# Attention times V in two column groups of 64 on TensorE, beside dense products in four of 32

## What was changed

The loop over the columns of V takes steps of 64 in place of 32: two matmuls for each block of keys instead of four, one for each head. Dense products, scores, denominators, transposes and the order of all steps stay as they are.

```diff
-                    for r in range(0, 128, 32):
+                    for r in range(0, 128, 64):
                         o = 1024 * (k % NP) + 512 * (r // 64)
-                        mi = nc.tensor.matmul(out=PVb[r:r + 32, q0:SPW],
-                                              lhsT=Vt[:, D * j + 128 * t + r:D * j + 128 * t + r + 32],
+                        mi = nc.tensor.matmul(out=PVb[r:r + 64, q0:SPW],
+                                              lhsT=Vt[:, D * j + 128 * t + r:D * j + 128 * t + r + 64],
                                               rhs=P[:, o:o + n], start=j == 0, stop=j == 4 * c + 3)
```

## The program it belongs to

```python
# per sequence: x is 2048 x 1024, 16 heads of 64
q, k, v = proj_heads(x, Wq), proj_heads(x, Wk), proj_heads(x, Wv)
attn = softmax(q @ k.T / 8 + causal_mask)
x = layernorm(x + concat_heads(attn @ v) @ Wo.T)
prev = x shifted by one row (zeros first)
xr, xk = mu_r * x + (1 - mu_r) * prev, mu_k * x + (1 - mu_k) * prev
out = sigmoid(xr @ W_r) * (square(relu(xk @ W_k)) @ W_v)
x = layernorm(x + out)
```

## Baseline

| | before |
|---|---|
| median of 3 runs | 1232.67 us (1230.85 to 1251.9) |
| the profiled execution | 1232.39 us, span 1231.1 us |
| TensorE (PE) busy | 1176.1 us, 96% of the span, 19056 matmuls |
| TensorE weight loads (PEld) | 581.2 us, 47%, over the matmuls |
| VectorE (DVE) | 758.4 us, 62% |
| ScalarE (ACT) | 718.9 us, 58% |
| GpSimd (POOL) | 384.1 us, 31% |
| granted clock of TensorE | 0.99 of full speed, mean of the span |

### Profiler output for the unedited kernel

One profiled execution on the slowest core, in us unless ns is written; L12 is line 12 of the kernel. 1 busy time (PEld: TensorE's weight loads), 2 busy tenths in 40 slices (PEclk: granted clock), 3 DMA queues, 4 the chain that ended last, 5 costly groups with the idle time before them and its releaser, 6 DMA issues.

```text
span 1231.1 us, 46589 instructions; the slowest of 8 cores (1220.4 to 1231.1 us)
## 1 busy us (share of the span) xinstructions
PE 1176.1 (96%) x19056; PEld 581.2 (47%) x19056; DVE 758.4 (62%) x1088; ACT 718.9 (58%) x983; POOL 384.1 (31%) x472
## 2 busy tenths in 40 slices
PE   7989999999999999999999999999998999989996
PEld 2455544444444443445655555544444444434453
DVE  2012368566795767852658275655768477686887
ACT  2345667666678776863335544667767677667221
POOL 4000316411264111542117411452116402274152
PEclk9999999999999999999999999999999999989998
DMA  9978568956322257043685537462460425722303
GB/s 203 156 238 229 122 168 193 192 177 234 123 101 81 89 187 219 26 142 116 195 259 191 148 110 236 151 186 84 155 211 31 147 88 201 264 79 88 138 2 137
DMA packets 42688, 187.66 MB, mean 152 GB/s; under 512 B 6392, under 2 KB 7024, under 8 KB 27376
## 3 DMA queue, kind: packets, MB, share of 16 engines
q0 software_dynamic: 18432, 115.35, 31.8%
q1 hardware_dynamic: 24048, 69.32, 18.1%
HBM read 173.91 MB, written 31.72 MB: 167 GB/s over the span
## 4 chain that ended last, share of the span: by engine, by line
PE 84%; DMA 6%; issue 4%; DVE 2%; POOL 2%; ACT 1%; SPq 0%; DVEq 0%; POOLq 0%; ACTq 0%
PE DB L927 53%; PE S L999 11%; PE PVb L1051 11%; PE S L927 6%; PE DB L1034 2%; PE DB L983 2%; DMA x<-x 1%; DMA y<-x 1%; DMA ring<-wscr 1%; DMA Vt<-wq 1%; DMA ring<-wk 1%; ACT P L1133 1%; DMA rscr<-rec 1%; DVE xk L1276 0%; POOL QO L1402 0%
## 5 line engine op out<-in xcount | busy, mean ns | idle before, releaser
L1133 ACT ACTIVATE P<-S 128x1024 bf16<-128x1024 f32 (+3 forms) x640 | 538.1, 897 | 138.6 <-PE S L999 137.1
L927 PE MATMUL DB<-xT,ring 128*32 128x512 bf16 (+1 forms) x3304 | 208.6, 380 | 9.2 <-DVE xT L1296 6.5
L999 PE MATMUL S<-QO,Kt 64*128 64x512 bf16 (+3 forms) x1280 | 178.7, 351 | 10.3 <-ACT P L1133 8.7
L1051 PE MATMUL PVb<-P,Vt 128*32 128x512 bf16 (+3 forms) x2560 | 177.9, 355 | 1.0 <-DVE P L1185 0.5
L1402 POOL TENSOR_TENSOR QO<-u_s,rb 128x512 bf16<-128x512 f32 x63 | 86.1, 1368 | 282.5 <-DMA rb<-rscr 279.7
L1336 POOL DMA_DIRECT2D ring<-wscr x88 | 51.2, 582 | 328.5 <-PE DB L927 262.3
L927 PEld LDWEIGHTS DB<-xT,ring 128*32 128x32 bf16 (+1 forms) x3304 | 110.0, 97 | 79.8 <-issue 15.8
L1212 DVE TENSOR_TENSOR psum<-psum,P 128x2048 bf16<-128x2048 bf16 x96 | 124.9, 1301 | 35.1 <-ACT P L1133 33.9
L1185 DVE TENSOR_TENSOR P<-P,tri_s 128x512 bf16<-128x512 bf16 x128 | 64.0, 501 | 96.6 <-ACT P L1133 96.4
L927 PE MATMUL DB<-ring,QO 128*32 128x512 bf16 (+1 forms) x1808 | 112.3, 382 | 4.7 <-DVE x L1235 3.0
L927 PE MATMUL DB<-xk,ring 128*32 128x512 bf16 (+1 forms) x1824 | 111.6, 380 | 4.2 <-DVE xk L1276 1.9
(11 more groups left out here) (149 smaller groups left out, 1401.0 us busy)
## 6 DMA issues: line engine op xcount, KB each, us to landing
ring<-wscr POOLq DMA_DIRECT2D x88, 1024.0 KB, 6.5
rb<-rscr SPq DMA_DIRECT2D x126, 128.0 KB, 4.0
x<-x SPq DMA_DIRECT2D x28, 512.0 KB, 6.9
y<-x SPq DMA_DIRECT2D x28, 512.0 KB, 5.6
wscr<-ring SPq DMA_DIRECT2D x12, 1024.0 KB, 7.1
xT<-xt POOLq DMA_DIRECT2D x6, 1024.0 KB, 11.8
Vt<-wq SPq DMA_DIRECT2D x4, 512.0 KB, 10.3
Vt<-xt SPq DMA_DIRECT2D x4, 512.0 KB, 11.5
```

Source lines behind the costliest of these rows:

```text
L927: mi = nc.tensor.matmul(out=out[r:r + w], lhsT=lhs[:, r:r + w], rhs=rhs, start=(cch == 0), stop=(cch == NCH - 1))
L999: mi = nc.tensor.matmul(out=S[k % 2][:, 512 * hh:512 * hh + n], lhsT=Kt[r, T * t + 128 * j:T * t + 128 * j + 128], rhs=QO[g % 2][r, SPW * ...
L1051: mi = nc.tensor.matmul(out=PVb[r:r + 32, q0:SPW], lhsT=Vt[:, D * j + 128 * t + r:D * j + 128 * t + r + 32], rhs=P[:, o:o + n], start=j == ...
L1133: nc.scalar.activation(out=P[:, p0:p0 + 1024].rearrange("p (h w) -> p h w", w=512)[:, :, 0:n], in_=S[k % 2][:].rearrange("p (h w) -> p h w ...
```

## Timing with the edit

Run time went up by 1.6%.

The kernel with the change takes 1253.58 us (median of 4 runs, 1252.38 to 1255.98) against 1233.36 us before: 1.0161 times the time, 95% interval 1.0136 to 1.0186, some 20 us slower. The profiled executions stand for these times: the eight cores' spans went from a mean of 1226.6 us to 1248.0 us.

What follows compares the result with a forecast made beforehand. The prediction took TensorE, busy 96% of the span, to bound the kernel: 300 x 0.10 = 30 us added, perhaps 2 us of it hidden by idle time, giving 1,261 us, range 1,234 to 1,271 us.

Steps and rivals of the forecast that it cites:

- the switch: Between product with V and dense product or denominators: a new change of tile shape costs about 0.10 us per unit.
- a change of the column width alone: On TensorE: costs about 0.10 us, read from product with V to transpose, 128 by 32 to 128 by 128, 0.54 us.
- The rival: Before transposes, fp32 data cost the 0.10 us; 64 to 32 columns needs no drain; time stays 1,232 us; no own chance.
- two groups of 64 run side by side: In the product with V: as S already does, streaming the same 1,024 columns per group.
- about 300 places pay 0.10 us each, 30 us: After the product with V: of 320 units about 300 pay anew, those followed by a transpose pay already.
- brings nothing by itself: In the product with V: halving 2,560 matmuls to 1,280 saves no time, as eight take 0.44 us, hardly more than streaming.
- perhaps 2 us: On TensorE: the part of the added 30 us that its idle time hides.
- slower by over 2%: Outcome for the whole kernel's time, given chance 0.65, against 0.32 for within 2% and 0.03 for faster by over 2%.

## Looking back

### Why the prediction was right on the switch and wrong on the rest

The kernel became slower because the change puts a change of column width between the product with V and what follows it, where there had been none. This is the main cause, and it was foreseen: product with V to dense product went from 0.44 to 0.55 us, to the denominators from 0.39 to 0.50 us, and TensorE's busy time rose by 30.5 us for 297 such places. With the dense products in groups of 64 too, the same product with V reached them in 0.45 us again, and the kernel took only 1.0044 times the time of before in place of 1.0161 times. Not all of that is the switch: against the change alone TensorE was busy for 9.0 us less, and its waits for instruction fetches, told below, were 3.9 us shorter.

- That a change of the column width alone, with the rows as they are, costs TensorE what other changes of tile shape cost: right. It was read from the step to the transposes, which had been dear already (0.54 us) and stayed so (0.55 to 0.56 us). The rival, that those 0.10 us came from the transposes' fp32 data and that 64 to 32 columns costs nothing, fell. The Trainium skill has a rule on such switches (TensorEngine Tiling (Array Packing), section Key Properties): changing the tiling mode, and not just the tile, drains TensorE. The trace agrees in that the step got longer, by 0.11 us here.
- That two groups of 64 run side by side, so that the columns streamed cost the same: right. The product's busy time is 180.0 us against 177.9 us.
- That about 300 places pay 0.10 us each, 30 us: right, and so close with some luck. There are 297, since 12 of the 320 products are followed by a transpose and 11 by scores. The step to what follows got 0.11 us longer, but only the cycles without denominators kept all of it; those with denominators, for which the forecast had no price of their own, took 0.08 us more. The busy time of a core rose by 30.5 us.
- That half the matmuls "brings nothing by itself": wrong. It was read from the length of the product alone, which stayed the same with half the matmuls. But each matmul is two instructions that have to be fetched, and the kernel before lost 10.6 us a core in waits for instruction fetches, at a number of instructions that is a multiple of 256 apart; on the slowest core each ended 0.96 to 1.57 us after a packet of instructions had landed. With 2,560 fewer instructions these waits were 4.4 us. With the change in place and most of the product's matmuls cut into two halves of their columns, which brings 2,048 instructions back for the same columns and the same switches, they were 10.2 us.
- That idle time hides "perhaps 2 us": wrong, in the main for that reason. Waits shrank by 9 us: 6 us at fetch boundaries and 3 us elsewhere, and what took the 3 us away no run tells. The 12.7 us of "issue" waits stood in the waits of TensorE before, unexplained, and should have been asked about.

So the forecast of 1,261 us was 7 us above the 1253.58 us measured, all of it in what was given back, and the outcome held likeliest, slower by over 2%, did not come: 1.6%.

### What to carry to other kernels

On TensorE, count the changes of tile shape along the order of the steps, columns as well as rows: each made the step 0.10 to 0.11 us longer here. A stage that is widened together with its neighbours saves these changes, but widening the dense products as well did not make this kernel faster than before (1.0044 times the time). The denominators kept groups of 32 there, and all three in groups of 64 were not tried. Before calling a change of the number of matmuls free, look at the "issue" waits and at the packets of the instruction queue: waits that stand multiples of 256 instructions apart, each just behind the landing of a packet, were instruction fetches here, and fewer matmuls shrank them.

### What the runs showed of the hardware that was not expected

- Instruction fetches cost time in this kernel, whose TensorE is busy for 96% of the span. With 98 packets of TensorE's instructions next to none of the waits at their boundaries was left, with 146 packets they were 4.4 us a core, with 154 to 156 packets 10.2 to 10.6 us, and with 172 packets 23.1 us. It isn't the total alone: with groups of 64 off the diagonal only (150 packets) it was 10.9 us on the four cores that are read. There the units on the diagonal, where 6 to 30 short matmuls of the denominators follow the product, had as many instructions as before; that the pace in these stretches decides was not tried.
- Four groups of 32 and two groups of 64 stream at the same pace in dense work too: 32 matmuls of one took 1.90 us, 16 of the other 1.89 us.
